# Last MLP stage: the high part of the modulated input copied on VectorE; a small exponential ahead of the rotary stages

## What was changed

In the plain MLP stage the calls of `modulate` inside the step (for the sequence three ahead) become `modulate_whole`, which writes only `hT`. A new VectorE function `high` copies `hT` into `h_hi` and raises a new semaphore, `high_ready`, for which GpSimd waits ahead of `input_lower`. In VectorE's order the copy stands between the addition and the (here empty) statistics. Sequences 0 to 2 of the stage still get both passes of ScalarE. Besides, one Exp of a 128 x 1 column is placed on ScalarE before the loop of the first rotary stage.

```diff
--- before.py
+++ after.py
@@ -98,6 +98,7 @@
         mean_var_of = {k: sb(f"mean_var_{k}", [P, 4]) for k in ("in", "new", "ctx")}
         met_slot = {k: sb(f"met_slot_{k}", [1, 1]) for k in ("in", "new", "ctx")}
         zero = sb("zero", [P, 1])
+        exp_first = sb("exp_first", [P, 1])
         mean_var = sb("mean_var", [P, NB, 2])
         rstd = sb("rstd", [P, NB])
         c_mean_var = sb("c_mean_var", [J, NB, 2])
@@ -165,6 +166,7 @@
 
         xn_ready, t_ready, h_ready = sem("xn_ready"), sem("t_ready"), sem("h_ready")
         parts_ready = sem("parts_ready")
+        high_ready = sem("high_ready")
         xb_ready, w_ready, x_done = sem("xb_ready"), sem("w_ready"), sem("x_done")
 
         qk_ready, v_ready = sem("qk_ready"), sem("v_ready")
@@ -573,6 +575,8 @@
 
                 def step(b, slot):
                     if off(st, b, 3):
+                        if not st["gated"]:
+                            pool.wait_ge(high_ready, b + 1)
                         input_lower(*off(st, b, 3), (slot + 3) % SLOTS)
                     if off(st, b, 0):
                         add_bias(st, b)
@@ -615,6 +619,14 @@
                 act.wait_ge(ld_w[mst["s"]], DMA_INC * len(load_order[mst["s"]]))
                 act.wait_ge(qk_ready, (st["kfirst"] + NB) * QK)
                 act.activation(w_part[mst["place"]]["q", "hi"][:, 0:cols], mst["w1"][:, :], ACT.Copy).then_inc(f_hi_done, 1)
+
+            def modulate_whole(st, b, slot, t_bank):
+
+                act.wait_ge(t_ready, b + (st["first"] + 1))
+                act.wait_ge(parts_ready, b + (st["first"] - 1))
+                act.activation(hT[:, slot % 2, :], bank[t_bank][:, 0:N], ACT.Identity,
+                               bias=at_b(shift_tab[:, st["tab"], :], b),
+                               scale=at_b(scale_tab[:, st["tab"], :], b)).then_inc(h_ready, 1)
 
             def modulate(st, b, slot, t_bank):
 
@@ -701,6 +713,8 @@
                             copy_qk(st, st, 0, 0, 0, i, 4 + i)
                     for b in range(2, SLOTS):
                         modulate(st, b, b, (ROT_FED_BANK if st["rot"] else FED_BANK)[b])
+                    if st["rot"]:
+                        act.activation(exp_first[:, :], at_b(shift_tab[:, 0, :], 0), ACT.Exp)
                     if not st["rot"]:
                         for e in range(1, st["lead"]):
                             for i in (0, 1):
@@ -814,7 +828,8 @@
                     if isinstance(b, int) and b == 0:
                         modulate(st, 2, 2, MLP_FED_BANK[2])
                     if off(st, b, 3):
-                        modulate(*off(st, b, 3), (slot + 3) % SLOTS, TURN_BANK[1 - slot % 2])
+                        (modulate if st["gated"] else modulate_whole)(
+                            *off(st, b, 3), (slot + 3) % SLOTS, TURN_BANK[1 - slot % 2])
                     if st["gated"] and isinstance(b, int) and b == NB - 2:
                         for early in range(2):
                             modulate(stages[st["s"] + 1], early, early, ROT_FED_BANK[early])
@@ -1203,6 +1218,11 @@
                             gate[:, i, slot:slot + 2, :].rearrange("p s n -> p (s n)"), ALU.add, ALU.mult)
                     last.then_inc(hid_ready, 1)
 
+                def high(st, b, slot):
+
+                    dve.wait_ge(h_ready, b + (first + 1))
+                    dve.tensor_copy(h_part["hi"][:, slot, :], hT[:, slot % 2, :]).then_inc(high_ready, 1)
+
                 def step(b, slot):
                     half = slot % 2
                     if st["gated"] and off(st, b, 0):
@@ -1216,6 +1236,9 @@
                             layer_norm(stages[st["s"] + 1], early, early % 2)
                     if off(st, b, -2):
                         add_product(*off(st, b, -2), 5 + slot % 2)
+                    if not st["gated"] and off(st, b, 3):
+                        high(*off(st, b, 3), (slot + 3) % SLOTS)
+                    if off(st, b, -2):
                         result_statistics(*off(st, b, -2))
 
                 over(dve, step)
```

## The program it belongs to

```python
def _adaln(x, c, lw, lb, gw, gb, bw, bb):
    g = (c @ gw + gb)[:, None, :]
    bt = (c @ bw + bb)[:, None, :]
    return _ln(x, lw, lb) * (1.0 + g) + bt
...
    # _L1_xcond_ref, after rotary self-attention and cross-attention (softmax over keys, 16 heads)
    ffn_in = _adaln(x, cond, ln2_w, ln2_b, g2_w, g2_b, b2_w, b2_b)
    h = jax.nn.gelu(ffn_in @ ff_w1 + ff_b1, approximate=False)      # 128 -> 512
    x = h @ ff_w2 + ff_b2 + x                                       # 512 -> 128
```

## The kernel as it stood

| | |
|---|---|
| time, median of 3 runs (lowest to highest) | 3443.62 us (3442.14 to 3443.81) |
| profiled execution, its own time | 3444.96 us |
| profiled execution, span | 3443.1 us |
| TensorE (PE) busy | 3406.4 us, 99% |
| VectorE (DVE) busy | 2742.4 us, 80% |
| ScalarE (ACT) busy | 2626.1 us, 76% |
| GpSimd (POOL) busy | 1913.7 us, 56% |
| chain that ended last | PE 96%, issue 1%, ACT 1%, POOL 1% |

### One profiled run, no edit

How to read it: one execution, slowest core, us unless ns; L and a number is a source line. 1 busy time by engine, 2 the same in 40 slices (tenths; PEclk the granted TensorE clock), 3 DMA queues, 4 the chain that set the end, 5 groups by cost and what they waited for, 6 DMA issues and landing times.

```text
span 3443.1 us, 118881 instructions
## 1 busy us (share of the span) xinstructions
PE 3406.4 (99%) x39124; PEld 3137.9 (91%) x39124; DVE 2742.4 (80%) x7267; ACT 2626.1 (76%) x10900; POOL 1913.7 (56%) x2123
## 2 busy tenths in 40 slices
PE   9999999999999999999999999999999999999999
PEld 8999999999999999989989899888899999999989
DVE  7777777777777777777788888888888888888843
ACT  6777777777777777776568877777888888888878
POOL 4444444444544445455566666666666666666644
PEclk9999999999999999999999999999999999999999
DMA  6000000000000000000000000000000000000001
GB/s 149 0 0 0 0 0 0 0 18 2 0 0 0 0 0 0 0 14 13 0 2 0 0 0 0 0 0 0 17 2 0 0 0 0 0 0 0 1 14 37
DMA packets 32844, 23.16 MB, mean 7 GB/s; under 512 B 12833, under 2 KB 29283, under 8 KB 32739
## 3 DMA queue, kind: packets, MB, share of 16 engines
q1 hardware_dynamic: 32451, 20.76, 2.4%
q10 hardware_dynamic: 288, 1.05, 0.1%
HBM read 17.61 MB, written 4.19 MB: 6 GB/s over the span
## 4 chain that ended last, share of the span: by engine, by line
PE 96%; issue 1%; ACT 1%; POOL 1%; DVE 1%; POOLq 0%; ACTq 0%; DVEq 0%
PE bank L1319 14%; PE bank L1332 14%; PE bank L1264 13%; PE bank L1342 13%; PE bank L1266 11%; PE bank L1265 11%; PE bank L1309 7%; PE bank L1295 7%; PE bank L1364 3%; PE bank L1257 1%; ACT probs L665 1%; PE bank L1259 0%; POOL probs L446 0%; POOL h_lo L459 0%; DVE rot_mul L1001 0%
## 5 line engine op out<-in xcount | busy, mean ns | idle before, releaser
L665 ACT ACTIVATE probs<-bank,neg_max 128x128 f32<-128x128 f32 (+1 forms) x4096 | 1460.0, 410 | 167.7 <-DVE neg_max L953 167.6
L446 POOL TENSOR_TENSOR probs<-probs,inv_sum 128x1024 f32<-128x1024 f32 (+1 forms) x512 | 943.4, 1843 | 347.3 <-DVE inv_sum L960 347.3
L665 ACT ACTIVATION_READ_ACCUMULATOR probs<-bank,neg_max 128x1 f32 x4096 | 1043.5, 255 | 0.0
L953 DVE TENSOR_REDUCE neg_max<-bank 128x4 f32<-128x512 f32 (+1 forms) x1024 | 655.3, 661 | 156.2 <-PE bank L1309 154.0
L1001 DVE TENSOR_TENSOR rot_mul<-bank,turns 128x512 f32<-128x512 f32 (+1 forms) x1024 | 647.5, 674 | 8.8 <-PE bank L1266 4.2
L1319 PE MATMUL bank<-ident,probs 128*128 128x128 f32 (+1 forms) x4096 | 590.1, 277 | 8.1 <-POOL probs L446 5.9
L674 ACT ACTIVATE probsT<-bank 120x512 f32<-120x512 f32 (+1 forms) x640 | 371.0, 608 | 281.3 <-PE bank L1319 280.1
L472 POOL TENSOR_TENSOR qT<-rot_mul 128x512 f32<-128x512 f32 x256 | 328.8, 1285 | 401.9 <-DVE rot_mul L1001 401.9
L1332 PE MATMUL bank<-probsT,v 128*64 128x128 f32 (+1 forms) x8192 | 505.0, 276 | 4.1 <-ACT probsT L674 4.1
L1342 PE MATMUL bank<-w_o,oT 128*128 128x128 f32 x4096 | 502.4, 276 | 1.4 <-ACT oT L681 1.4
L423 POOL TENSOR_TENSOR rstd<-mean_var,minus_half 128x1 f32 (+1 forms) x384 | 216.3, 563 | 502.7 <-DVE mean_var L878 494.5
(11 more groups left out here) (136 smaller groups left out, 6841.1 us busy)
## 6 DMA issues: line engine op xcount, KB each, us to landing
out<-x_all SPq DMA_DIRECT2D x64, 64.0 KB, 1.5
ctx_all<-in_ctx SPq DMA_DIRECT2D x1, 2880.0 KB, 33.3
w_o<-in_L_xcond_o_w SPq DMA_DIRECT2D x2, 512.0 KB, 12.4
rot_mul<-in_L_xcond_sa_wkv SPq DMA_DIRECT2D x2, 512.0 KB, 4.8
w<-in_L_xcond_ff_w SPq DMA_DIRECT2D x3, 256.0 KB, 4.5
w<-in_L_xcond_ca_wkv SPq DMA_DIRECT2D x2, 384.0 KB, 3.6
rot_mul<-in_L_xcond_q ACTq DMA_DIRECT2D x1, 512.0 KB, 3.8
rot_mul<-in_L_xcond_k ACTq DMA_DIRECT2D x1, 512.0 KB, 5.7
```

Source lines behind the costliest of these rows:

```text
L446: pool.tensor_tensor(pg, pg, r, ALU.mult).then_inc(p_ready, 1)
L665: last = act.activation(probs[:, c_, k, 0:nk], bank[c_][:, k * nk:(k + 1) * nk], ACT.Exp, bias=neg_max[:, par, h:h + 1], accum_out=row_sum ...
L953: dve.tensor_reduce(neg_max[:, par, HC * c_:HC * c_ + HC], bank[c_][:, 0:HC * st["nk"]].rearrange("p (h j) -> p h j", h=HC), AX_X, ALU.max ...
```

## Forecast, written ahead of the run

The prediction took the last stage's ring of waits, not ScalarE's load, as the bound. It summed 3443.6 + 0.5 (ring) - 0.7 (table load) to about 3443.4 and predicted 3443.3 us, range 3438.5 to 3447.0.

## Timing with the edit

Change in run time: +0.14%.

The kernel takes 3448.04 us (median of 20 runs, 3446.16 to 3449.40) against 3443.64 us before (20 runs); the ratio is 1.0014, with a 95% interval of 1.0007 to 1.0020. The profiled execution took 3447.75 us, its span is 3445.9 us.

A forecast was written before the change was run, and what follows sets the result against it.

The forecast's parts named there:

- the ring of waits of the last stage: Last MLP stage: transposition, pass, copy, low part and next products stay as long as before; -2 to +3 us, likeliest +0.5.
- the load of ScalarE's table for the exponential: Before the first rotary softmax: the small exponential moves a table load of 1.28 us into 11.8 us of idle time.
- The chance of a slower kernel: Whole kernel: chance 0.06 of being slower by over 0.2%, needing VectorE and GpSimd to disturb each other in every step.
- ScalarE's load was not the limit of the last stage: Last MLP stage: ScalarE is busy 69.45 of 80 us, TensorE 79.35; the saved 0.45 us per sequence is off the path.
- The bound of 0.53 us per four sequences: Last MLP stage: loop 7.32 us against unrolled tail 6.79, so a perfect change returns about 7.4 us over 14 turns.
- The length of the ring from the pass on: Last MLP stage: pass, handover, copy, handover as 0.46 + 0.08 + 0.24 + 0.08 = 0.86 us, against 0.88 before.
- the extra wait on GpSimd: Last MLP stage: a second wait on GpSimd may add 0.06 us to the ring.
- a gain of 0.7 us: Start of the first rotary stage: counted from the 1.28 us table load, as VectorE limits parts of that start as well.
- Disturbance between VectorE and GpSimd: VectorE and GpSimd hindering each other in every step, needed for slower by over 0.2%; chance 0.06.

## Review

### Why the prediction was wrong

**The main cause of the slower kernel is the place of the new 4-byte tile, not the moved work.** The tile takes 32 bytes of each partition ahead of most buffers, and thereby changes the distance between the high and low parts of the modulated inputs, which TensorE streams, and buffers ahead of the tile, the split weights among them. The kernel before with nothing but that unused tile takes 3449.9 us (ratio 1.0019, 1.0010 to 1.0028), and the whole change with its tile allocated last takes 3441.2 us (ratio 0.9993, 0.9984 to 1.0002), against 3448.0 us as it was made. Twelve products of the cross-attention take 1.46 us with the old distance, 1.50 in the changed kernel. TensorE is busy for 740.0 of the 743.9 us of that stage, so all of it is paid: the stage, in which no instruction changed, got longer by 3.49 us, and 55 steps of the gated MLP, where TensorE is busy all the time, by 2.04 (130.27 to 132.31). In the first self-attention a step takes 12.02 us before and 12.03 with the tile alone, though its products are slower too: a shorter wait around the transposition takes it up.

Point by point:

- **The sum had only terms for changed instructions.** It added two: the ring of waits of the last stage (TensorE's transposition, ScalarE's pass, the copy, GpSimd's low part, the next products) and the load of ScalarE's table for the exponential, "3443.6 + 0.5 - 0.7". That gives 3443.4, the forecast was 3443.3. This is the step that failed: a declaration was read as free, and the term for what it moves, about +7 us (from 0.9993 to 1.0014 of 3443.6), was missing. The chance of a slower kernel rested on VectorE and GpSimd disturbing each other in every step, which is not what slowed TensorE's products.
- **That ScalarE's load was not the limit of the last stage: right.** ScalarE got rid of 0.45 us per sequence, and with the old buffer places the stage went from 112.71 to 111.65 us between its first and last addition, 0.017 us per sequence. (The bound of 0.53 us per four sequences compared the loop with a tail of "the same work"; that tail has three transpositions to the loop's four.)
- **The length of the ring from the pass on: right in its sum.** From the start of ScalarE's pass to the start of the low part I expected 0.86 us, with a copy of 0.24 us and two handovers of 0.08. The lines below have 3383.48 - 3382.61 = 0.87 us and a copy of 0.23 (its mean is 227 ns), with handovers of 0.03 into the copy and 0.15 into the low part. The second handover may hold the extra wait on GpSimd, counted as up to 0.06; the short first one made up for it.
- **Its effect: of the wrong sign, but small.** I put the ring at +0.5 us over the stage, and the traces show about -1.1 us: with the copy alone the stage takes 111.79 us instead of 112.71. The sum began at ScalarE's pass and left out the stretch ahead of it. Over 44 sequences of the stage the pass starts 0.50 us after the transposition before and 0.47 after, and the low part 1.38 and 1.35 us after it: 0.03 us for each of 28 pairs, or about 0.9 us (an estimate). Why the relieved ScalarE starts sooner is not shown. The whole kernel with the copy alone takes 3442.7 us, ratio 0.9997 (0.9988 to 1.0006), which can't be told from no change.
- **The exponential: a gain of 0.7 us was counted.** It takes the table load off the path to the first softmax exponential, which comes 1.27 us sooner (13.41 us behind the last addition of the gated MLP instead of 14.68), but the first addition of the rotary stage does not: 33.77 us, and 33.79 in a kernel without it, both free of the lower clock there. The kernel with it alone takes 3441.4 us, ratio 0.9993 (0.9984 to 1.0002). So the time may hold the gain, but it was not reached in the way that was counted, and no gain is not excluded.
- **Disturbance between VectorE and GpSimd: seen on VectorE, and off the path.** VectorE's normalization now runs together with GpSimd's low part and bias and takes 0.501 us on average instead of 0.346, and yet the stage got shorter.

The timeline of the last stage after, one step (start, length, instruction; idle time before it and what ended it):

```profile
3382.10 0.27 PE L1280 MATMUL bank<-ident,xn 128*128 128x128 f32 x1
...
3382.61 0.46 ACT L627 ACTIVATE hT<-bank,shift_tab,scale_tab 128x128 f32<-128x128 f32 x1 [0.28 <-PE bank L1280]
...
3383.10 0.23 DVE L1224 CAST h_hi<-hT 128x128 fp32r<-128x128 f32 x1 [0.39 <-ACT hT L627]
...
3383.48 0.46 POOL L461 TENSOR_TENSOR h_lo<-hT,h_hi 128x128 fp32r<-128x128 f32 x1 [1.11 <-DVE h_hi L1224]
3383.54 0.48 DVE L944 TENSOR_SCALAR xn<-x_all,mean_var,rstd 128x128 f32 x1 [0.21 <-issue]
```

### What to carry to other kernels

A declaration is part of a change: where TensorE is busy nearly all the time, as here, look at what a new buffer moves, and allocate small helpers behind everything that TensorE streams. When a trace shows the loss in code that was not touched, compare a recurring event stage by stage, with the granted clock of each stretch beside it, then run the kernel before with the declaration alone; and measure the change itself with all old buffers at their old places. When a change takes work off an engine that is 87% busy beside one that is 99% busy, follow the ring of waits between them, not the load.

### What the runs showed of the hardware

- **The pace of a stream of 256-column products depends on where the streamed buffers lie relative to others.** With the four buffers of high and low parts moved by 32 bytes (and those behind them by 64) the kernel takes 3449.5 us, with a shift by 64 bytes of all that stands behind a small tile 3453.75, with one by 256 bytes 3443.2, and with every buffer moved by 32 bytes 3443.2, against 3443.3 to 3443.5 before. Twelve products of 256 columns take 1.49, 1.52, 1.46 and 1.46 us. The distance counts, and a shift by 256 bytes brings the old pace back. Other matmuls of the same stage, on q and k and on the probabilities, keep their pace within 0.003 us per step though their buffers moved too. That the other side of the distance is the weights, which TensorE loads while it streams the parts, is argued from this and not shown: x, the context, tables and biases also stand ahead of the moved buffers. Shifts of 96, 128 and 192 bytes weren't tried.
- The Trainium skill (TensorE: Matmul & The Clock Gate, Part 2, Step-by-step: what each phase is for) has two independent read ports of TensorE into SBUF, so that "Loading the next tile's weights doesn't steal SBUF read bandwidth from the running matmul." The runs here differ from it only if the weights are the other side of the distance; in any case a stream of products with the same instructions took 1.46 to 1.52 us by the place of its buffers, and the measurement decides.
- **VectorE's normalization took longer where it began behind a GpSimd instruction.** In 80 us of the last stage all 44 normalizations after begin while GpSimd is at work, and they take 0.501 us on average; before, the same instruction took 0.346 there. Kernels with the copy and all old buffer places show it too (0.500 and 0.502), so the moved buffers are not the reason. Before, 11 of 43 normalizations also overlap with GpSimd's low part, but VectorE began first each time, by 0.19 us, and they take 0.346 like the others. GpSimd's low part takes 0.457 us on average after and 0.461 before. Groups by line in the last stage after:

```profile
L944 DVE TENSOR_SCALAR xn<-x_all,mean_var,rstd 128x128 f32 x44 | 22.0, 501 | 13.3 <-issue 13.3
L1224 DVE CAST h_hi<-hT 128x128 fp32r<-128x128 f32 x44 | 10.0, 227 | 15.0 <-ACT hT L627 15.0
L461 POOL TENSOR_TENSOR h_lo<-hT,h_hi 128x128 fp32r<-128x128 f32 x44 | 20.1, 457 | 41.7 <-DVE h_hi L1224 41.7
```

  The Trainium skill (SBUF — State Buffer, SBUF: two separate sides) says that VectorE and GpSimd share a pair of ports, which a VectorE instruction needs in a two-port mode or with two inputs in SBUF; whichever begins first holds the pair for its whole instruction, and the other is fully blocked. The trace agrees in so far as the engine that began later, VectorE at 3383.54 after GpSimd at 3383.48, is the one that took longer. It differs in the amount: the low part had 0.40 us left, and the normalization took only 0.13 us more than the mean before, so the measurement decides. No run here separates the ports from other causes.
